# Two routers merged into their stages of experts, with the bias product at the end

### What does this kernel compute?

```python
# layer 0, an: the normed rows
shared = jax.nn.gelu(an @ sh_w1 + sh_b1, approximate=False) @ sh_w2 + sh_b2
logits = an @ router_w + router_b
aff = jax.nn.softmax(logits, axis=-1)
topv, topi = jax.lax.top_k(aff, K_ACT)
gates = jnp.sum(jax.nn.one_hot(topi, E_R, dtype=aff.dtype) * topv[..., None], axis=-2)
h = jax.nn.gelu(jnp.einsum('bsd,edh->besh', an, re_w1) + re_b1[None, :, None, :], approximate=False)
routed = jnp.einsum('bse,besh,ehd->bsd', gates, h, re_w2) + jnp.einsum('bse,ed->bsd', gates, re_b2)
return shared + routed + an + attn_out
...
# layer 1, flat: the normed rows
probs = jax.nn.sigmoid(flat @ router_w.T)
scores, idx = jax.lax.top_k(probs, TOPK)
w = scores / (jnp.sum(scores, axis=-1, keepdims=True) + 1e-06)
comb = jnp.zeros((T, E), dtype=flat.dtype)
comb = comb.at[jnp.arange(T)[:, None], idx].add(w)
h = jnp.maximum(jnp.einsum('td,edh->teh', flat, ew1) + eb1[None, :, :], 0.0)
eo = jnp.einsum('teh,eho->teo', h, ew2) + eb2[None, :, :]
routed = jnp.einsum('teo,te->to', eo, comb)
return shared + routed.reshape(b, s, -1)
```

### What was edited?

The router and the experts of a mixture become one block, without a barrier between them. The rows' high part is now copied on ACT and the low part subtracted on DVE, ahead of the gates' chain, and POOL splits weights alone. PE issues the `up` of experts 0 and 1 right behind the logits; `down` of expert 0 waits, through `gated`, for a count that DVE gives behind the gates and the adds of `extra`. The gates are turned behind that `down`. The first turn is written out, and the loops begin at the second. In layer 0 one of the two adds of `extra` to X stands in DVE's queue between `less_ready` and the wait for the exponentials. The product of gates and biases, and its add to X, stand behind the last expert.

```diff
@@ FirstLayers
-        self.rows_split, self.weights_split = m.tally("expert_rows_split"), m.tally("expert_weights_split")
+        self.weights_split = m.tally("expert_weights_split")
...
-
-    def split_rows(self, pool):
-        nc = self.nc
-        nc.gpsimd.tensor_copy(self.xh[:], self.m.xT[:]).then_inc(self.rows_split.sem, 1)
-        self.rows_split.wait(pool, 1)
-        nc.gpsimd.tensor_tensor(self.xl[:], self.m.xT[:], self.xh[:], ALU.subtract).then_inc(self.rows_split.sem, 1)
...
@@ experts_stage
-def router_stage(nc, m, name, E, top, wr, br, b2, soft, extra, first_layers):
+def experts_stage(nc, m, name, n_experts, E, top, wr, br, b2, soft, extra, func, fl):
...
         with nc.Block() as block:
             @block.sync
             def _(sp):
-                for i in range(first_layers.unroll):
-                    first_layers.load(sp, i, i)
-
-            @block.gpsimd
-            def _(pool):
-                first_layers.split_rows(pool)
-                for i in range(first_layers.unroll):
-                    first_layers.split(pool, i, 0)
+                for i in range(unroll):
+                    fl.load(sp, i, i)
+                with sp.Fori(1, turns) as t:
+                    for i in range(unroll):
+
+                        down_made.wait(sp, 2 + (t - 1) * unroll + i + 1)
+                        fl.load(sp, i, t * unroll + i)
 
             @block.tensor
...
-                    out = ps[:, 0, 32 * t:32 * t + E]
-                    ins = nc.tensor.matmul(out, m.xT[:, t * P:(t + 1) * P], wr[:], start=True, stop=True)
+                    ins = nc.tensor.matmul(ps[:, 4, 32 * t:32 * t + E], m.xT[:, t * P:(t + 1) * P], wr[:],
+                                           start=True, stop=True)
                 ins.then_inc(made.sem, 1)
-                gates_ready.wait(pe, 1)
+                pe.sem_inc(down_made.sem, 2)
+
+                xh_ready.wait(pe, 1)
+                xl_ready.wait(pe, 1)
+
...
+                def turn_gates():
+                    gates_ready.wait(pe, 1)
+                    for t in range(PAIRS):
+                        ins = nc.tensor.transpose(ps[0:E + 1, 6 + t // 4, (t % 4) * P:(t % 4 + 1) * P],
+                                                  m.gates[:, t, 0:E + 1], m.ident[:])
+                    ins.then_inc(turned.sem, 1)
+
+                up(0, 0)
+                up(1, 1)
+                less_ready.wait(pe, 1)
+                down(0, 0)
+                turn_gates()
+                up(2, 2)
+                gT_ready.wait(pe, 1)
+                down(1, 1)
+                for i in range(3, unroll):
+                    up(i, i)
+                    down(i - 1, i - 1)
+                down(unroll - 1, unroll - 1)
+                with pe.Fori(1, turns) as t:
+                    up(0, t * unroll)
+                    for i in range(1, unroll):
+                        up(i, t * unroll + i)
+                        down(i - 1, t * unroll + i - 1)
+                    down(unroll - 1, t * unroll + unroll - 1)
+
+                h_ready.wait(pe, 2 + chunks * n_experts)
                 for t in range(PAIRS):
-                    ins = nc.tensor.transpose(ps[0:E + 1, 2 + t // 4, (t % 4) * P:(t % 4 + 1) * P],
-                                              m.gates[:, t, 0:E + 1], m.ident[:])
-                ins.then_inc(turned.sem, 1)
-                gT_ready.wait(pe, 1)
-                for t in range(PAIRS):
-                    ins = nc.tensor.matmul(ps[:, 4 + t // 4, (t % 4) * P:(t % 4 + 1) * P], gT[:, t * P:(t + 1) * P],
+                    ins = nc.tensor.matmul(ps[:, t // 4, (t % 4) * P:(t % 4 + 1) * P], gT[:, t * P:(t + 1) * P],
                                            b2[:], start=True, stop=True)
                 ins.then_inc(b_made.sem, 1)
 
+            @block.gpsimd
+            def _(pool):
+                for i in range(unroll):
+                    fl.split(pool, i, 0)
+                with pool.Fori(1, turns) as t:
+                    for i in range(unroll):
+
+                        up_made.wait(pool, chunks * ((t - 1) * unroll + i + 1))
+                        fl.split(pool, i, t)
+
             @block.scalar
             def _(act):
+                def hidden(i, e):
...
+                nc.scalar.copy(xh[:], m.xT[:]).then_inc(xh_ready.sem, 1)
+                act.sem_inc(h_ready.sem, 2)
                 less_ready.wait(act, 1)
                 nc.scalar.activation(probs, work, ACT.Exp, scale=1.0 if soft else -1.0).then_inc(exps_ready.sem, 1)
+                for i in range(2):
+                    hidden(i, i)
                 turned.wait(act, 1)
-                nc.scalar.copy(gT[:], ps[0:E + 1, 2:4, :].rearrange("p b n -> p (b n)")).then_inc(gT_ready.sem, 1)
-                gT_ready.wait(act, 1)
+                nc.scalar.copy(gT[:], ps[0:E + 1, 6:8, :].rearrange("p b n -> p (b n)")).then_inc(gT_ready.sem, 1)
+                for i in range(2, unroll):
+                    hidden(i, i)
+                with act.Fori(1, turns) as t:
+                    for i in range(unroll):
+                        hidden(i, t * unroll + i)
 
             @block.vector
             def _(dve):
...
                 V, gates = nc.vector, m.gates[:, :, 0:E]
+                left = list(extra)
+
+                def add_extra():
+                    if left:
+                        chain.link(V.tensor_tensor(m.X[:], m.X[:], left.pop(0)[:], ALU.add))
+                xh_ready.wait(dve, 1)
+                V.tensor_tensor(xl[:], m.xT[:], xh[:], ALU.subtract).then_inc(xl_ready.sem, 1)
...
                     V.tensor_tensor(work, work, over(one), ALU.subtract).then_inc(less_ready.sem, 1)
+                    add_extra()
                     exps_ready.wait(dve, 1)
...
                 V.tensor_copy(one[:, 0:1], m.gates[:, 0, 0:1]).then_inc(gates_ready.sem, 1)
-                for e in extra:
-                    chain.link(V.tensor_tensor(m.X[:], m.X[:], e[:], ALU.add))
-                b_made.wait(dve, 1)
-                chain.link(V.tensor_tensor(m.X[:], m.X[:], ps[:, 4:6, :].rearrange("p b (t d) -> p (b t) d", d=D),
-                                           ALU.add))
...
+                while left:
+                    add_extra()
+
                 dve.sem_inc(gated.sem, 2 + PAIRS)
...
                 gated.wait(dve, 2 + PAIRS + PAIRS * n_experts)
+                b_made.wait(dve, 1)
+                chain.link(V.tensor_tensor(m.X[:], m.X[:], ps[:, 0:2, :].rearrange("p b (t d) -> p (b t) d", d=D),
+                                           ALU.add))
+                own.close(chain.n)
+    for tally in (made, exps_ready, less_ready, gates_ready, turned, gT_ready, b_made, xh_ready, xl_ready):
+        tally.close(1)
...
@@ build
-            router_stage(nc, m, "r0", 31, 3, m.wr0, m.br0, m.b2_0, True, [m.AO, m.Y], fl)
-            experts_stage(nc, m, "e0", 32, ACT.Gelu, fl)
+            experts_stage(nc, m, "e0", 32, 31, 3, m.wr0, m.br0, m.b2_0, True, [m.AO, m.Y], ACT.Gelu, fl)
...
-            router_stage(nc, m, "r1", 8, 2, m.wr1, None, m.b2_1, False, [], fl)
-            experts_stage(nc, m, "e1", 9, ACT.Relu, fl)
+            experts_stage(nc, m, "e1", 9, 8, 2, m.wr1, None, m.b2_1, False, [], ACT.Relu, fl)
```

More of the change, by code:

```diff
@@ L2050, in split @@
                                 ).then_inc(self.weights_split.sem, 1)
-def router_stage(nc, m, name, E, top, wr, br, b2, soft, extra, first_layers):
+def experts_stage(nc, m, name, n_experts, E, top, wr, br, b2, soft, extra, func, fl):
     ps = m.ps
+    unroll, chunks = fl.unroll, fl.chunks
+    loaded, weights_split = fl.loaded, fl.weights_split
+    up_made, h_ready, down_made, gated, gate_staged = (m.tally("expert_" + n) for n in (
+        "up_made", "hidden_ready", "down_made", "gated", "gate_staged"))
     made, exps_ready, own, less_ready, gates_ready, turned, gT_ready, b_made = (m.tally("router_" + n) for n in (
@@ L2059, in router_stage @@
         "bias_made"))
+    xh_ready, xl_ready = m.tally("expert_rows_high"), m.tally("expert_rows_low")
+    turns = n_experts // unroll
+    assert turns * unroll == n_experts and unroll >= 3
+    even = unroll % 2 == 0
     SPARE = 8 - top
@@ L2062, in router_stage @@
         sb = m.scoped(ctx, name)
+        W2, B1, w1h, w1l, xh, xl = fl.W2, fl.B1, fl.w1h, fl.w1l, fl.xh, fl.xl
+        hid = sb("hid", [P, 2, chunks, ROWS])
+        gate = sb("gate", [P, 2, PAIRS])
         a, w_ = sb("a", [P, PAIRS, E + SPARE]), sb("work", [P, PAIRS, E + SPARE])
         best = sb("best", [P, PAIRS, 8])
-        one = sb("one", [P, PAIRS])
-        tot = sb("tot", [P, PAIRS])
+        one, tot = sb("one", [P, PAIRS]), sb("tot", [P, PAIRS])
         gT = sb("gT", [E + 1, ROWS])
@@ L2093, in _, with up @@
-                ins.then_inc(turned.sem, 1)
-                gT_ready.wait(pe, 1)
-                for t in range(PAIRS):
-                    ins = nc.tensor.matmul(ps[:, 4 + t // 4, (t % 4) * P:(t % 4 + 1) * P], gT[:, t * P:(t + 1) * P],
```

(116 more changed lines are left out.)

### What does the profiler show before the change?

One profiled execution on the slowest core, in us unless ns is written; L12 is line 12 of the kernel. 1 busy time (PEld: TensorE's weight loads), 2 busy tenths in 40 slices (PEclk: granted clock), 3 DMA queues, 4 the chain that ended last, 5 costly groups with the idle time before them and its releaser, 6 DMA issues. The chain is left out here.

```text
span 1276.0 us, 21899 instructions
## 1 busy us (share of the span) xinstructions
PE 1122.8 (88%) x7023; PEld 877.7 (69%) x7043; DVE 816.7 (64%) x1976; ACT 569.0 (45%) x972; POOL 586.5 (46%) x455
## 2 busy tenths in 40 slices
PE   6999999999999597898874899889999857959997
PEld 4677777777776266455553799678898844747987
DVE  5467678678674587499984477677888635831112
ACT  2677777776776043134331344453344312404241
POOL 4477677577673151256664122285556404330110
PEclk9899999999999697599995899899999878958999
DMA  5154113122110000132220011443444000010110
GB/s 126 40 145 101 40 41 75 39 61 55 39 39 1 0 1 1 39 79 68 67 59 18 25 41 41 97 89 102 100 114 118 20 1 1 0 50 17 36 47 17
DMA packets 115838, 65.32 MB, mean 51 GB/s; under 512 B 91356, under 2 KB 110920, under 8 KB 115784
## 3 DMA queue, kind: packets, MB, share of 16 engines
q1 hardware_dynamic: 115784, 64.62, 20.9%
HBM read 63.86 MB, written 0.52 MB: 50 GB/s over the span
## 5 line engine op out<-in xcount | busy, mean ns | idle before, releaser
L533 POOL TENSOR_TENSOR l_probs_low<-l_probs,l_probs_high 128x512 fp32r<-128x512 f32 x96 | 127.6, 1329 | 133.0 <-ACT l_probs L492 132.9
L2253 DVE SCALAR_TENSOR_TENSOR X<-ps,e_gate,X 128x128 f32<-128x128 f32 x328 | 88.5, 343 | 127.2 <-PE ps L2206 126.2
L491 ACT ACTIVATE l_probs_high<-ps 128x512 fp32r<-128x512 f32 (+1 forms) x208 | 124.7, 600 | 85.2 <-PE ps L386 83.9
L603 DVE TENSOR_REDUCE l_mx<-ps 128x1 fp32r<-128x1602 f32 x64 | 116.8, 1825 | 66.1 <-PE ps L363 66.1
L631 DVE TENSOR_TENSOR l_probs_low<-l_probs,l_probs_high 128x512 fp32r<-128x512 f32 (+1 forms) x112 | 118.4, 1062 | 27.5 <-ACT l_probs L492 27.2
L2236 ACT ACTIVATE e_hid<-ps,e_b 128x1024 f32<-128x1024 f32 x68 | 75.9, 1116 | 122.1 <-PE ps L2196 122.1
L2206 PEld LDWEIGHTS ps<-e_w,e_hid 128*128 128x128 f32 x1088 | 125.5, 192 | 3.7 <-ACT e_hid L2236 1.9
L2206 PE MATMUL ps<-e_w,e_hid 128*128 128x128 f32 x1088 | 127.0, 276 | 0.0
L492 ACT ACTIVATE l_probs<-ps 128x512 f32<-128x512 f32 (+1 forms) x208 | 123.9, 596 | 0.0
L1594 POOL TENSOR_TENSOR l_krec<-l_n,nhalf 128x26 f32<-128x26 f32 x16 | 71.6, 4477 | 65.2 <-DVE l_n L1888 65.1
L2047 POOL CAST e_w_high<-e_w 128x128 fp32r<-128x128 f32 (+1 forms) x41 | 14.8, 360 | 168.1 <-DMA e_b<-in_b 151.7
(11 more groups left out here) (350 smaller groups left out, 2517.7 us busy)
## 6 DMA issues: line engine op xcount, KB each, us to landing
l_ctxT<-in_ctxT SPq DMA_DIRECT2D x32, 600.4 KB, 4.7
ctx_nat<-in_ctx SPq DMA_DIRECT2D x16, 576.0 KB
wide_context<-in_ctx SPq DMA_DIRECT2D x16, 576.0 KB
l_ctx<-in_ctx SPq DMA_DIRECT2D x16, 576.0 KB
e_w<-in_w SPq DMA_DIRECT2D x18, 256.0 KB, 3.0
e_w<-in_w SPq DMA_DIRECT2D x64, 64.0 KB, 1.8
X<-in_x SPq DMA_DIRECT2D x1, 512.0 KB, 3.9
wqC<-in_wqC SPq DMA_DIRECT2D x1, 512.0 KB
```

Of the source, the lines that this page charges most:

```text
L491: nc.scalar.activation(ph[0:r, s, :], score, ACT.Exp).then_inc(probs_high, 1)
L533: return nc.gpsimd.tensor_tensor(out, x, high, ALU.subtract)
L603: nc.vector.tensor_reduce(mx[:, b, r:r + 1], ps[:, MAXB:MAXB + 4, :].rearrange("p c n -> p (c n)")[:, 0:CTX + 1], axis=AX.X, op=ALU.max).t ...
L2253: nc.vector.scalar_tensor_tensor(out=m.X[:, tile, :], in0=ps[:, 4 + 2 * (i % 2) + tile // 4, (tile % 4) * P:(tile % 4 + 1) * P], scalar=ga ...
```

### How fast was the old version?

| what | value |
|---|---|
| time, median of 3 (lowest to highest) | 1275.62 us (1269.66 to 1278.42) |
| the profiled execution: its time, and its span | 1277.77 us, 1276.0 us |
| PE busy | 1122.8 us, 88% of the span |
| DVE, ACT, POOL busy | 816.7, 569.0, 586.5 us |
| granted clock, mean | 0.916 |
| layer 0: logits begin; first `up`; first `down`; X complete | 690.13; 709.11; 713.70; 816.1 us |
| layer 1: logits begin; first `up`; first `down`; X complete | 1131.87; 1150.94; 1164.87; 1271.55 us |
| PE busy and granted clock, 694 to 700 us | 0.01 us, 0.50 |
| the same, 704 to 709 us | 2.74 us, 0.50 |
| the same, 709 to 713 us | 3.89 us, 0.52 |
| the same, 713 to 717 us | 4.00 us, 1.00 |
| the same, 1150 to 1155 us | 4.05 us, 0.50 |
| the same, 1155 to 1160 us | 5.00 us, 0.84 |
| `down` of one expert at full clock, layer 0; layer 1 | 1.95; 7.30 us |

### What was expected?

Bound by a chain (logits, DVE's gates, turn, bias product, add, barrier), not an engine, where the change acts. 10.5 (layer 1) + 8.5 (layer 0) - 2.6 (ends) = about 16.5 us off 1275.6, so 1259 us, range 1251 to 1267.

### What happened to the run time?

Run time went down by 1.5%.

The changed kernel took 1255.88 us, median of 4 (1254.25 to 1262.09), against 1277.02 us for the kernel before in the same comparison: a ratio of 0.985, 95% interval 0.980 to 0.990. The profiled execution took 1262.09 us with a span of 1259.8 us.

What follows compares the result with a forecast made beforehand.

Steps and rivals of the forecast that it cites:

- Layer 1, the first products 7.5 us after the logits, the third expert's 10.5 us ahead with the turn taken off: In layer 1, products begin at the first split's end, 1139.4 instead of 1150.94 us; third expert 11.5 ahead, less about 1.
- Layer 1, the gates ready while the first products still run: In layer 1, two experts' products take about 13.9 us, past the gates, ready at about 1142 us.
- Layer 0, the gates and the adds beside them set the first second product, 11.9 us behind the logits: In layer 0, gates ready at 699.9 us and an added 1.22 us add, about 0.8 unhidden, put that product near 702.
- Layer 0, the third expert 10.4 us ahead, or 7.9 if the hole keeps the clock at half, 8 to 9 taken: In layer 0, the third expert starts near 705 instead of 715.4 us, or near 707.5 at half clock; 8 to 9 gained.
- The end, 1.3 us a layer given back for the bias add: At both layers' ends the bias product runs beside DVE's last adds; its 1.22 us add and a handover cost 1.3 us.
- The strongest rival, a clock kept at half through layer 1's first turn: Holes in PE's work keep half clock through layer 1's first turn; kernel about 1292 us; slower by over 1%: 0.04.

### Why was the prediction right, and where a term was off?

**What the change did.** The kernel went from 1277.0 to 1255.9 us (ratio 0.985, interval 0.980 to 0.990). The main cause is that PE's work no longer stands in line behind the routers: the bias product with its add went behind the last expert, and the first two experts' products went beside the gates' chain. The two mixtures, from logits to finished X, shrank from 126.0 and 139.7 us to 118.1 and 128.0, together 19.6 us. With the bias product and its add put back in front, and all else as changed, they were 11.5 us longer; with only the first products held back until the gates were ready, 8.4 us longer; with both undone and only the single block kept, 15.7 of the 19.6 us were gone. The other 3.9 came with the single block: no barrier and handover, but also the rows split on ACT and DVE and one add in layer 0's chain of gates; these were not taken apart. The parts aren't additive: from the single block alone, the early products gave 4.2 us and the late bias product 7.3, both together 15.7. Much of the missing 4 us went into a slower clock. With the products early but the bias product in front, the first second product came 9.2 us sooner over both layers, nearly the 9.9 that the early products bring beside a late bias product. But PE paused 1.1 to 1.4 us each for a copy and an add in front of it, and the granted clock fell to 0.50, and that product took 3.78 and 9.86 us instead of 2.24 and 7.30.

**The forecast** of 1259 us, range 1251 to 1267, held: 3 us too high. It took 16.5 us off where the two layers gave 19.6: 2.3 more in layer 1, 0.7 in layer 0 and 0.2 at the ends.

**Layer 1, the first products 7.5 us after the logits, the third expert's 10.5 us ahead with the turn taken off: right in kind, too small.** The third expert's products moved 12.8 us. The mis-sized term is the start: it took the moment at which the weights had been split in the kernel before. There the split ended 7.5 us after the logits, in both traces; with the change it ended after 5.9 and 6.0 us. Before, POOL had split the rows first, SP's issue of the second load took 1.70 to 1.78 us instead of 0.43 meanwhile, and the first load was there only 5.5 to 5.6 us after the logits' start; with the rows split on ACT and DVE it was there after 3.9 to 4.3 us, in six traces. The row split as the cause wasn't tested by itself, and in layer 0 of the kernel before, with loads a quarter of the size, issues beside the same split took 0.43 us at most. The rest is the products' time up to the first `down`: 13.3 us instead of 13.9.

**Layer 1, the gates ready while the first products still run: right.** They were 9.0 us early, and with the gates' chain made 5 us longer the layer grew by 0.1 us only.

**Layer 0, the gates and the adds beside them set the first second product, 11.9 us behind the logits: right.** It was 12.1. The gates came 1.0 us later than before, where 0.8 was forecast for the add in their chain. With the chain made 5 us longer this layer grew by 6.1 us.

**Layer 0, the third expert 10.4 us ahead, or 7.9 if the hole keeps the clock at half, 8 to 9 taken: it was 9.2, with a relapse of the clock.** PE waited 2.4 us between the first products and the second. Busy time and granted clock of the changed kernel's stretches, as the row of windows gives them (stretch, length, busy of PE, PEld, DVE, ACT, POOL, granted clock, DMA):

```profile
699.00:704.50 5.50, 5.30 (x12) 3.61 (x12) 5.22 (x30) 2.97 (x4) 2.86 (x6) 0.51 0.14 35
704.50:707.70 3.20, 1.03 (x9) 1.06 (x10) 2.12 (x7) 0.95 (x1) 0.00 (x0) 1.00 0.00 0
707.70:711.20 3.50, 3.50 (x18) 2.99 (x18) 1.77 (x7) 0.06 (x1) 0.00 (x0) 0.52 0.08 24
711.20:716.00 4.80, 4.80 (x32) 4.29 (x32) 2.15 (x10) 2.27 (x3) 0.75 (x2) 1.00 0.09 24
```

The clock had come up to 2.4 GHz just as PE ran out of work, and fell to 1.2 GHz once more behind the hole: the second product took 2.72 us and the turn 1.91. Without the hole (products behind the gates) they took 1.95 and 1.04. The relapse cost 1.5 us beside the 2.4 of the wait: 4.1 us instead of 2.6 from the first second product to the third expert. The Trainium skill, "TensorE: Matmul & The Clock Gate", section "What's actually happening", says that the clock follows how busy the engine has been lately; by that rule, the trace agrees: 1.03 us busy of 3.20, then 0.52.

**The end, 1.3 us a layer given back for the bias add: right.** From the third expert to finished X it was 1.3 us more in layer 0 and 1.1 in layer 1.

**The strongest rival, a clock kept at half through layer 1's first turn, did not come about.** It would have meant about 1292 us. In the changed kernel PE was busy for all 13.3 us from the first product to the first `down`, and that `down` took 7.31 us, as at full clock before (7.30). Such a slowing does exist: with the bias product in front, behind pauses of 1.2 and 1.4 us the same `down` took 9.86 us.

**What stays open.** The median moved by 21.1 us, the layers by 19.6. In the profiles the part outside both layers varied from 1003 to 1014 us, over all kernels. Two traces each put it at 1010.3 and 1006.8 us before and at 1013.6 and 1007.0 us with the change, so no gain or loss there is shown. By the median times the parts undone cost less than by the layers: 4.6 us instead of 8.4 for the held-back products, 9.1 instead of 11.5 for the bias product in front, 13.8 instead of 15.7 for the single block alone. These medians and the change's are of different series, so the order of the parts is shown, and their worth to the whole kernel only to some 4 us.

### What carries over to other kernels?

A router whose result is only needed at the second product can share a block with its experts: the first products need the normed rows alone, and a bias term that is merely added can go last. Undo such reorderings one at a time and also all together; here either alone gave 4 to 7 us and both 15.7. Once the work overlaps, see which side ends last: layer 0 still waits for the gates, so a shorter chain on DVE should help only there, and by no more than the 2.4 us wait and the 1.5 us of slower clock behind it (an estimate from the rows above).

### What did the runs show of the hardware?

A wait costs more than its length when it lets TensorE's clock fall. Holes of 2.4 us (PE busy 1.03 of 3.20 us) and 7.75 us were followed by 16 entries of `down` that took 2.72 and 3.75 us instead of 1.95.

Most of the spread between two executions of the same kernel lay ahead of both mixtures. The spans of the kernel before were 1276.0 and 1272.0 us, and layer 0's logits began at 690.1 and 686.5 us. In the same 50 us ahead of them the granted clock was 0.65 in the first trace and 0.79 in the second. With the change the spans were 1259.8 and 1253.6 us, the logits began at 694.6 and 687.9 us, and the clock there was 0.63 and 0.76. The first and the second trace of the kernel before, with the columns as above:

```profile
500.00:550.00 50.00, 42.69 (x179) 23.37 (x178) 29.07 (x87) 12.60 (x21) 13.35 (x12) 0.65 0.11 26
```

```profile
500.00:550.00 50.00, 41.48 (x196) 22.53 (x196) 33.64 (x110) 13.47 (x23) 14.51 (x15) 0.79 0.16 38
```

DVE and POOL slowed each other. The add that the change puts between `less_ready` and the exponentials took 1.47 us beside POOL's splits, and a POOL cast begun within it 0.69 instead of 0.29:

```profile
699.65 1.47 DVE L2201 TENSOR_TENSOR X<-X,AO 128x1024 f32<-128x1024 f32 x1
...
700.59 0.69 POOL L2041 CAST e_w_high<-e_w 128x128 fp32r<-128x128 f32 x1 [0.55 <-DMA e_b<-in_b]
```

Another add of this size, of Y, took 1.22 us at 705.30 us, when POOL was idle. In all six traces with this add the cast begun within it was 0.44 to 0.61 us ahead of the add's end and ended 0.14 to 0.16 us behind it, as if it had to wait for that end. The Trainium skill, "Advanced Engine Details and Errata", section "VectorE Performance Modes", says that VectorE's second SBUF port is shared with GpSimd, so that GpSimd's instructions and VectorE's two-port instructions block each other, and its table has no two-port mode for tensor_tensor, which this add is. By that table the add and the casts would run free of each other; the measurement decides, and they did not. That the port is what held them is not shown here.
